# Reordering the start of a routed cross-attention and FFN kernel on five engines

### Which function is being tuned?

```python
expert_ids = jnp.minimum(jnp.clip(token_ids, 0, 12499) // 3125, 3)
h = layernorm(x)
for e in range(4):            # ctx holds four 256x256 matrices; Wg = Wu = Wd = ctx
    g = silu(einsum('bsd,fd->bsf', h, Wg[e]))
    u = einsum('bsd,fd->bsf', h, Wu[e])
    y = einsum('bsf,df->bsd', g * u, Wd[e])
    out = where((expert_ids == e)[..., None], y, out)
x = x + out
h = layernorm(x)
gate, up = h @ dequant(gate_W).T, h @ dequant(up_W).T
x = x + (gelu_tanh(gate) * up) @ dequant(down_W).T
```

### What does the change do?

Seven edits to the order of the work. (1) SyncE waits for gathers 0 to 5, not for gather 3, before it starts the second load of gate/up codes. (2) The fifth gather, `gather(4)`, stands ahead of `inv_std(1)` on GpSimd. (3) On GpSimd the scales of pairs 1 to 7 and `dequant_gu(1)` stand ahead of the down scales, `dequant_d(0)` and `inv_std(5)`; as `gu_nat` is then written again earlier, each half waits for the transposes of pair 0. (4) ScalarE computes its tile numbers between the copies of the context matrices, and the last two behind the first normalisation. (5) VectorE computes its tile numbers in three parts, and `gated(0)` stands ahead of the statistics of tiles 3 and 4; the last six numbers stand behind the statistics of tiles 5 and 6. (6) On ScalarE `copy_item_a(3)` stands ahead of `copy_item_h(4)`. (7) VectorE's `decode_d(1)` moves from ahead of the split of the second layer's activations into the first pair of chunk 0.

```diff
--- before.py
+++ after.py
@@ -240,9 +240,10 @@
 
             load_codes(0, 0, EARLY)
             load_scales(0, 0, EARLY)
-            sp.wait_ge(s_x[3], 16)
+            for j in range(6):
+                sp.wait_ge(s_x[j], 16)
             load_codes(1, EARLY, NPAIR // 2)
-            for j in range(CT, TT):
+            for j in range(6, TT):
                 sp.wait_ge(s_x[j], 16)
             sp.dma_start(d_sc[:, :, :], down_s.rearrange("(h p) b -> p h b", p=P)).then_inc(s_dsc, 16)
             sp.wait_ge(src_ps, 1)
@@ -303,11 +304,13 @@
                 nc.gpsimd.indirect_dma_start(out, bass.IndirectOffsetOnAxis(ap=src[:, j:j + 1], axis=0),
                                              x_sb[:, j * D:(j + 1) * D], None).then_inc(s_out[j], 16)
 
-            def dequant_gu(g):
+            def dequant_gu(g, reused=False):
 
 
                 pool.wait_ge(gu_codes, g + 1)
                 for m in range(2):
+                    if reused:
+                        pool.wait_ge(w_ps, m + 1)
                     nc.gpsimd.tensor_tensor(
                         gu_nat[:, m, :, :].rearrange("p i (b c) -> p (i b) c", c=BLOCK),
                         gu_code[:, 256 * m:256 * (m + 1)].bitcast(fp8).rearrange("p (b c) -> p b c", c=BLOCK),
@@ -342,15 +345,15 @@
                 pool.wait_ge(s_gusc[part], 32)
                 for m in range(2):
                     shift_scales(gu_sc[:, m, first:end, :].rearrange("p g b -> p (g b)"))
-                pool.wait_ge(scales_ok, 5 if part else 2)
+                pool.wait_ge(scales_ok, 4 if part else 2)
 
             gather(0)
             gather(1)
             gather(2)
             inv_std(0)
             gather(3)
+            gather(4)
             inv_std(1)
-            gather(4)
             gather(5)
             gather(6)
             inv_std(2)
@@ -359,14 +362,14 @@
             dequant_gu(0)
             inv_std(3)
             inv_std(4)
-            inv_std(5)
+            shift_gu_scales(1, EARLY, NPAIR)
+            dequant_gu(1, True)
             pool.wait_ge(s_dsc, 16)
             shift_scales(d_sc[:, :, :].rearrange("p h b -> p (h b)"))
-            pool.wait_ge(scales_ok, 3)
+            pool.wait_ge(scales_ok, 5)
             dequant_d(0)
+            inv_std(5)
             inv_std(6)
-            shift_gu_scales(1, EARLY, NPAIR)
-            dequant_gu(1)
             for t in range(NPAIR):
                 if 0 < t < LATE:
                     dequant_gu(t + EARLY)
@@ -712,14 +715,15 @@
 
             act.wait_ge(code_ok, 1)
             code = act.value_load(item_code[0:1, 0:1], min_val=0, max_val=E ** ITEMS - 1)
-            copy_c(0, 0)
-            copy_c(0, 1)
-            tile = [tile_number(nc.scalar, code, i) for i in range(CT)]
-            copy_c(1, 0)
-            copy_c(1, 1)
+            tile = [0]
+            for half in range(2):
+                for kt in range(KT):
+                    copy_c(half, kt)
+                    n = len(tile)
+                    tile += [tile_number(nc.scalar, code, i) for i in (n, n + 1)]
             normalise_item(0)
+            tile += [tile_number(nc.scalar, code, i) for i in range(len(tile), ITEMS)]
             copy_item_h(0)
-            tile += [tile_number(nc.scalar, code, i) for i in range(CT, ITEMS)]
             normalise_item(1)
             normalise_item(2)
             silu(0)
@@ -740,8 +744,8 @@
             normalise_item(7)
             normalise_item(8)
             silu(3)
+            copy_item_a(3)
             copy_item_h(4)
-            copy_item_a(3)
             normalise_item(9)
             normalise_item(10)
             normalise(0, 0)
@@ -941,16 +945,17 @@
             dve.wait_ge(s_gupk[0], 32)
             decode_gu(0)
             ln_stats(0)
-            tile = [tile_number(nc.vector, code, i) for i in range(CT)]
+            tile = [tile_number(nc.vector, code, i) for i in range(3)]
             ln_shift(0)
             ln_stats(1)
             plan_masks()
             ln_shift(1)
+            tile += [tile_number(nc.vector, code, i) for i in range(3, 5)]
+            gated(0)
             ln_stats(2)
-            tile += [tile_number(nc.vector, code, i) for i in range(CT, ITEMS)]
-            gated(0)
             ln_shift(2)
             ln_stats(3)
+            tile += [tile_number(nc.vector, code, i) for i in range(5, ITEMS)]
             gated(1)
             residual1(0)
             ln_stats(4)
@@ -975,8 +980,6 @@
             ln_stats(6)
             gated(4)
             ln_shift(6)
-            dve.wait_ge(d_nat_ok, 1)
-            decode_d(1)
             for kt, psum in enumerate((ps_h, ps_w)):
                 lo_h(0, kt, psum)
             gated(5)
@@ -1002,7 +1005,7 @@
                 if last:
                     for kt, psum in enumerate((ps_h, ps_w)):
                         lo_h(1, kt, psum)
-                elif not first:
+                else:
                     decode_d(t + 1)
                 multiply(2 * t + 1, 1)
                 if early:
```

### What does the profiler show before the change?

One profiled execution on the slowest core, in us unless ns is written; L12 is line 12 of the kernel. 1 busy time (PEld: TensorE's weight loads), 2 busy tenths in 40 slices (PEclk: granted clock), 3 DMA queues, 4 the chain that ended last, 5 costly groups with the idle time before them and its releaser, 6 DMA issues.

```text
span 207.4 us, 3153 instructions
## 1 busy us (share of the span) xinstructions
PE 186.3 (90%) x1059; PEld 158.7 (77%) x1059; DVE 107.3 (52%) x241; ACT 78.1 (38%) x138; POOL 92.6 (45%) x116
## 2 busy tenths in 40 slices
PE   4783399798999999999999999999999999999950
PEld 1641388686888888888888888888888888888840
DVE  3752348769568789888898834231121112111150
ACT  2333256558343646343434344323223232323210
POOL 6665810053065756646464732265523422243233
PEclk9999589999999999999999999999999999999995
DMA  5336195000000000000000000000000000000002
GB/s 171 111 77 227 30 260 179 0 2 0 5 0 0 3 0 0 0 3 0 0 0 3 0 2 0 3 25 25 25 28 0 0 0 0 3 0 0 0 25 76
DMA packets 6781, 6.67 MB, mean 32 GB/s; under 512 B 2928, under 2 KB 6000, under 8 KB 6768
## 3 DMA queue, kind: packets, MB, share of 16 engines
q1 hardware_dynamic: 6000, 4.40, 7.1%
q0 software_dynamic: 768, 2.10, 3.4%
HBM read 5.44 MB, written 1.05 MB: 31 GB/s over the span
## 4 chain that ended last, share of the span: by engine, by line
PE 83%; DVE 5%; DMA 4%; POOL 3%; issue 2%; DVEq 1%; POOLq 1%; ACT 1%; ACTq 0%
PE bank L395 44%; PE bank L522 22%; PE bank L442 4%; PE bank L466 4%; DMA x_sb<-in_x,src 4%; PE bank L488 3%; PE bank L499 2%; POOL out_x L303 1%; POOL x_sb L297 1%; PE bank L454 1%; PE bank L404 1%; PE bank L431 1%; DVEq L190 1%; DVE d_pk L833 1%; POOLq L38 1%
## 5 line engine op out<-in xcount | busy, mean ns | idle before, releaser
L329 POOL TENSOR_TENSOR prod_lo<-prod,prod_hi 128x512 fp32r<-128x512 f32 x31 | 40.4, 1303 | 61.5 <-ACT prod_hi L630 61.5
L395 PE MATMUL bank<-hT_hi,wgu_hi 128*128 128x512 f32 x128 | 51.4, 401 | 0.4 <-DVE hT_lo L801 0.4
L991 DVE TENSOR_TENSOR prod<-act_sb,bank 128x512 f32<-128x512 f32 x31 | 21.3, 686 | 57.3 <-PE bank L395 57.2
L395 PE MATMUL bank<-hT_hi,wgu_lo 128*128 128x512 f32 x128 | 50.6, 396 | 0.0
L395 PE MATMUL bank<-hT_lo,wgu_hi 128*128 128x512 f32 x128 | 50.5, 395 | 0.0
L691 ACT ACTIVATE act_sb<-bank 128x512 f32<-128x512 f32 x32 | 19.2, 599 | 41.9 <-PE bank L395 41.9
L522 PE MATMUL bank<-wd_hi,prod_hi 128*128 128x256 f32 x128 | 33.0, 291 | 0.0
L522 PE MATMUL bank<-wd_lo,prod_hi 128*128 128x256 f32 x128 | 31.9, 281 | 0.0
L630 ACT ACTIVATE prod_hi<-prod 128x512 fp32r<-128x512 f32 (+1 forms) x33 | 20.3, 619 | 28.4 <-DVE prod L991 27.0
L395 PEld LDWEIGHTS bank<-hT_hi,wgu_lo 128*128 128x128 f32 x128 | 24.1, 188 | 5.8
L395 PEld LDWEIGHTS bank<-hT_hi,wgu_hi 128*128 128x128 f32 x128 | 24.1, 188 | 5.4 <-DVE hT_lo L801 0.8
(11 more groups left out here) (101 smaller groups left out, 221.6 us busy)
## 6 DMA issues: line engine op xcount, KB each, us to landing
ctx_sb<-in_ctx SPq DMA_DIRECT2D x2, 512.0 KB, 4.3
d_pk<-in_L_ffn_down_W_packed SPq DMA_DIRECT2D x1, 1024.0 KB, 5.6
gu_pk<-in_L_ffn_gate_W_packed SPq DMA_DIRECT2D x1, 512.0 KB, 6.5
gu_pk<-in_L_ffn_up_W_packed SPq DMA_DIRECT2D x1, 512.0 KB, 7.5
gu_pk<-in_L_ffn_gate_W_packed SPq DMA_DIRECT2D x1, 384.0 KB, 3.1
gu_pk<-in_L_ffn_up_W_packed SPq DMA_DIRECT2D x1, 384.0 KB, 4.7
gu_pk<-in_L_ffn_gate_W_packed SPq DMA_DIRECT2D x1, 128.0 KB, 4.5
gu_pk<-in_L_ffn_up_W_packed SPq DMA_DIRECT2D x1, 128.0 KB, 4.4
```

The source lines that it names most:

```text
L329: nc.gpsimd.tensor_tensor(prod_lo[:, 1 - u, :], prod_sb[1 - u][:, :], prod_hi[:, 1 - u, :].bitcast(fp32), ALU.subtract).then_inc(i_lo_ok, 1)
L395: mm = nc.tensor.matmul(psum, w, m, start=first and n == 0, stop=last and n == 3 * len(terms) - 1, skip_group_check=True)
L991: tt(prod_sb[1 - u][:, :], act_sb[:, u, :], ps_up[u][:, :], ALU.mult).then_inc(inter_ready, 1)
```

### What were the times without the change?

| | before |
|---|---|
| device time, median of 3 | 209.33 us (208.96 to 210.23) |
| the profiled execution's own time | 209.52 us |
| its span | 207.4 us |
| TensorE busy | 186.3 us (90%) |
| VectorE busy | 107.3 us (52%) |
| GpSimd busy | 92.6 us (45%) |
| ScalarE busy | 78.1 us (38%) |

### What happened to the run time?

Run time went down by 3.2%.

The kernel after takes 202.88 us, median of 4 runs (202.77 to 203.07), against 209.44 us for the kernel before (4 runs): 6.56 us less, a ratio of 0.9684 with a 95% interval of 0.9653 to 0.9715. The profiled execution took 203.07 us and its span is 200.9 us, 6.5 us shorter than the span before.

What follows compares the result with a forecast made beforehand. A chain of small steps bounds the kernel until 24 us, TensorE from about 50 us. Gains of 4.2 + 0.9 + 0.4 = 5.5 us, less 0.7, gave 209.3 - 4.8 = 204.5 us, range 202.6 to 206.9.

Steps and rivals of the forecast that it cites:

- the second gated product: On VectorE: behind the statistics of tiles 5 and 6 and six fills, start at about 24.3 us, 4.2 us earlier than 28.52.
- The place of the gain: TensorE is the limit from about 50 us on, so only an earlier first gate/up product, before at 50.47 us, counts.
- The first gated product: On VectorE: start at about 17.1 us instead of 23.50, as items 1 and 2 are normalised at about 15.6 us.
- The swapped copies: On ScalarE: copying the attention tile first takes about 0.9 of the 1.18 us wait at 40.61 us.
- The down decode taken out from ahead of the split: On VectorE: of the second down decode's 2.9 us, only the 0.42 us of TensorE's wait is gained.
- The 0.7 us taken off for a collision: Pair 1's scaling on GpSimd at about 32 us slows the first down decode by up to 1.5 us; 0.7 charged.
- The way to a slower time: GpSimd's power for tiles 0 and 1 waits behind scales landing some 7 us later: about 211 us; slower: chance 0.03.

### Why was the prediction right in its direction and short by 1.6 us?

The main cause: of the 6.56 us that the kernel became faster (209.44 to 202.88), some 4.5 come from the gathers of x landing earlier, and with them the second gated product, as the second load of gate/up codes no longer runs beside the gathers and the fifth gather is issued earlier; a part of those 4.5 is TensorE's clock, which no longer falls. With the old order of the fifth gather and of that load put back, the kernel took 208.37 us (ratio to the kernel before 0.9898, against 0.9684 for the whole change: 4.5 us, give or take about 1.3, an estimate from the two intervals); with the new order of the two alone put into the kernel before, 206.11 us (0.9792, 4.4 us). At the first gate/up product the two traces show 5.4 us lost and 2.3 gained, so the size is rough, but it is the largest part either way. About 1 to 1.5 us come from VectorE's new order (put in alone 0.9926, taken out 0.9757 against 0.9684), and some 0.7 from ScalarE's fills, whose loss the intervals don't resolve but the trace shows at the first gate/up product. These parts need not add up exactly, as each moves what the others wait for. The other edits (GpSimd's order, the swapped copies, the moved down decode) were not run alone, and what is said of them is read from traces.

- **The place of the gain was right.** The prediction said that TensorE is the limit from 50 us on and that only the start of the first gate/up product counts. It moved by 6.72 us (50.47 to 43.75), and what follows takes 156.9 us before and 157.2 after.
- **The first gated product: right.** Expected at 17.1 us, it came at 17.16. And it was right that this 6.3 us would not carry over whole: in the kernel before with VectorE's order alone, that product came 5.7 us earlier and the kernel gained 1.5.
- **The second gated product: the term that was too small.** The prediction let it stand behind the seventh gather, landing at 21 us, and six tile numbers, at 24.3 us, and gave it 4.2 us. It came at 23.09, which is 5.43 us earlier than before. The tile numbers were as said (2.34 us of issue against 2.4), but the seventh gather was there by 20.0 us, as the statistics of tiles 5 and 6 ran from 19.58 on without a wait. It was there because the load of codes now waits for the sixth gather (19.01 us, before 15.90). The prediction did not price that wait. With the load's old wait put back alone, the kernel took 206.24 us, 2.9 us more, its statistics waited for the gathers of tiles 5 and 6 until 20.09 and 21.48 us, and its second gated product started at 24.67, close to the 24.3 forecast: the forecast fits a kernel in which the load was not moved. Before the change the load filled the DMA engines at 18 to 20 us (share 1.05), and the fifth gather took 4.3 us to land (5.8 in the kernel with the old order put back); in a kernel where no such load was in flight it took 3.0 (issued at 13.65, there at 16.63). The Trainium skill, in "DMA: Bandwidth & Descriptors" (Queues, rings and completion order), says that each DMA engine takes turns, packet by packet, between the queues that have work; gathers from GpSimd's queue landing later while SyncE's queue fills the engines agrees with that.
- **TensorE's clock: not named, though the 4.2 us hold some of it.** Before the change TensorE stood still from 18.6 to 23.97 us, the granted clock was 0.50 (the 1.2 GHz level) from 22 to 26 us, and the eight products at 24.45 took 3.40 us; after it they take 1.99 at 1.00 (2.4 GHz), which is 1.4 us less. In the kernel with the old gather and load order, 11 products on zeros put into TensorE's pauses brought the eight products from 3.62 to 1.89 us, and the kernel from 208.37 to 206.40 us (1.8 us by the ratios, with the fifth gather 1.6 us earlier in that trace and about 1 us lost again to a collision). It is 1.2 and 2.4 GHz that the Trainium skill names: in "TensorE: Matmul & The Clock Gate" (Part 1: The HAM clock gate), its table of the clock gate gives the lower one as the state behind an idle stretch and the higher as the busy state; the traces agree, with 0.50 behind the pause and 1.00 again from 28 us on. This gain isn't to be added to the 5.43 us: the eight products lie between the two gated ones, and the old start of the second, 28.52 us, from which the prediction subtracted its 24.3, had the slow products in it. So the sum held part of the clock's gain without the prediction knowing of it.
- **The swapped copies: right.** 0.9 us were expected of the 1.18 us wait of the product behind `copy_item_a(3)`; the wait is 0.25 us now, 0.93 less. This is read from the traces alone.
- **The down decode taken out from ahead of the split: gained, and lost again just before.** 0.42 us were expected at the first gate/up product, but from the product behind the swapped copies to there the shift only grows from 6.62 to 6.72 us. Two things lie in that 0.10. The eight products just ahead of it came 6.16 us earlier (48.06 to 41.90), so 0.56 us were gained at the split itself, where TensorE's wait of 0.42 us is gone; and 0.46 us had been lost between 34 and 41.9 us, for the reason in the last point of this list.
- **The 0.7 us taken off for a collision: it did not take place.** The prediction had pair 1 scaled on GpSimd beside the first down decode. The scales did land at about 32 us (31.77), but the decode had run at 30.15 to 31.6, since everything before it was over 5 us earlier, and its step took 0.43 us. Such a collision does cost time: in the kernel with the old gather and load order and TensorE kept busy, the decode met the scaling at 32.66 us, two of its steps took 0.95 and 1.08 us instead of 0.23 and 0.22, and TensorE waited 1.10 us for the gated product behind them. The Trainium skill, in "SBUF — State Buffer" (SBUF: two separate sides), calls the port pair that VectorE and GpSimd share an exclusive lock for a whole instruction; steps that grow by some 0.7 to 0.9 us beside a GpSimd instruction of about 1 us fit that.
- **The way to a slower time** (the power of tiles 0 and 1 held behind the scales of pair 1 and the down scaling on GpSimd) took place on a small scale. The scaling of the down weights ran from 34.79 to 35.83 us, the variance step on VectorE beside it took 0.69 us (0.17 before), and GpSimd took the power at 35.94. As the trace has it, the second layer's normalisation on ScalarE came later by that, and four of TensorE's transposes of its result took 0.93 us (0.60 before); this is where the 0.46 us above were lost. In the kernel with ScalarE's fills put back the same variance step took 0.26 us and 0.4 us of a delay were made up there, which agrees; no run took GpSimd's order out.

So 4.2 + 0.9 + 0.4 - 0.7 = 4.8 us was forecast. At the first gate/up product the traces have 5.43 (second gated product), 0.26 (by the products at 26.06 us, 31.75 before, in part since the transposes of `gu_nat` were done in TensorE's wait), 0.93 (swapped copies), 0.56 (the split) and 0.46 lost: 6.72. The place of the gain, the direction and the range held, the range by 0.3 us; the reason given for the second gated product left out what mattered most, that the load and the gathers share the DMA engines, and both large errors (1.2 us there, 0.7 for the collision) went the same way. Not settled: how the 4.5 us divide exactly between arrival and clock, and what the fifth gather's place brings alone (1.6 us by difference).

### What carries over to other kernels?

Before crediting a reordering on a compute engine, look at what the DMA engines carry while the next needed transfer is in flight: a large load (768 KB, issued from 15.90 us) that was first read at 30.93 us, issued among small gathers that were needed at once, cost 2.9 us here, and one wait on the issuing engine took it away. When a chain of small steps has TensorE waiting for several microseconds, count the products behind the pause at the lower clock too (3.4 us against 2.0 for eight here). And where a step is moved earlier on two engines that disturb each other, work out both new times before charging a collision: here both moved, by different amounts, and missed each other by 0.2 us (the decode ended at 31.6 us, the scales landed at 31.77).

### What did the runs show of the hardware that was not expected?

The loss to the clock depends on a chain in which small delays grow: with the load's old wait put back alone the load starts 3 us earlier (15.76 instead of 19.01 us) and the second gated product moves by 1.6 us (23.09 to 24.67), but TensorE then pauses from 22.9 to 25.41 us, the clock falls to 0.50, and the first gate/up product moves by 2.8 us (43.75 to 46.51). In the kernel before with VectorE's order alone the eight runs behind its ratio spread from 207.06 to 209.57 us, with a mean granted clock between 0.972 and 0.985; the four of the kernel after, in whose trace the clock does not fall there, have 0.988 to 0.991 and spread over 0.3 us.
